# Routed experts: the first layer as one plain fp32 product in place of three fp32r products

### What does this kernel compute?

```python
x = _ln(hidden_after_attn, ln2_weight, ln2_bias).reshape(-1, H)
...
padded_tokens = jnp.zeros((N_EXP * cap + 1, H), x.dtype).at[slot].set(x[tok_id])[:-1]
...
exp_in = padded_tokens.reshape(N_EXP, cap, H)
act = jax.nn.gelu(jnp.einsum('ech,ehf->ecf', exp_in, moe_w1), approximate=False)
exp_out = jnp.einsum('ecf,efh->ech', act, moe_w2).reshape(N_EXP * cap, H)
weighted = exp_out * padded_probs[:, None].astype(exp_out.dtype)
moe = jnp.zeros((N, H), exp_out.dtype).at[padded_ids].add(weighted)
```

### Which lines change?

The split of rows and weights on VectorE goes, with its four tiles. The scaled rows are written in fp32 to a tile that holds two experts, and each hidden block is one fp32 matmul of the loaded weights with these rows. The compiler puts a plain fp32 product on TensorE as two matmuls (L1981: 64 products in the program, 128 matmuls in the profile).

```diff
@@ -510,10 +510,8 @@
-        xe, ide, xeT = Fm("xe", [P, 2, CT, RW]), Fm("ide", [P, 2, CT], I32), Fm("xeT", [P, T])
-
-        xh, xl = Fm("xh", [P, 2, CAP], F32R), Fm("xl", [P, 2, CAP], F32R)
-        w1h, w1l = Fm("w1h", [P, 2, HID], F32R), Fm("w1l", [P, 2, HID], F32R)
+        xe, ide = Fm("xe", [P, 2, CT, RW]), Fm("ide", [P, 2, CT], I32)
+        xeT = Fm("xeT", [P, 2, CAP])
@@ -1338,20 +1336,8 @@
                         dve.wait_ge(G_hp, NJ * G_ROUNDS.passed("h", it, ahead, "h", e - 2, c))
-
-                        xe_c = xeT[:, 0:n * P]
-                        own.link(v.tensor_scalar(xe_c, bank[6 + (3 * e + c) % 2][:, 0:n * P], lnc[:, 2:3], lnc[:, 3:4],
-                                                 ALU.mult, ALU.add))
-                        if c == 0:
-
-                            dve.wait_ge(G_w[e], it * 32 + 32 * (1 + ahead))
-                            dve.wait_ge(G_hp, NJ * G_ROUNDS.passed("h", it, ahead, "h", e - 2, 2))
-                            own.link(v.tensor_copy(w1h[:, e, :], gw1[:, e, :]))
-                            own.link(v.tensor_tensor(w1l[:, e, :], gw1[:, e, :], w1h[:, e, :].bitcast(F32), ALU.subtract))
-                        cols = slice(n0 * P, (n0 + n) * P)
-                        own.link(v.tensor_copy(xh[:, e, cols], xe_c))
-                        v.tensor_tensor(xl[:, e, cols], xe_c, xh[:, e, cols].bitcast(F32), ALU.subtract).then_inc(G_ts, 1)
-                        dve.wait_ge(G_ts, G_ROUNDS.passed("t", it, ahead, "t", e, c))
+                        v.tensor_scalar(xeT[:, e, n0 * P:(n0 + n) * P], bank[6 + (3 * e + c) % 2][:, 0:n * P],
+                                        lnc[:, 2:3], lnc[:, 3:4], ALU.mult, ALU.add).then_inc(G_ts, 1)
@@ -2047,10 +2031,8 @@
                             pe.wait_ge(G_hs, NJ * G_ROUNDS.passed("h", it, False, "h", e1, c1) - (NJ - 1 - m))
 
-                            for i, (w_, x_) in enumerate(((w1h, xh), (w1l, xh), (w1h, xl))):
-                                ins = t_.matmul(bank[m][:, 0:n * P], w_[:, e, m * P:(m + 1) * P],
-                                                x_[:, e, n0 * P:(n0 + n) * P], start=(i == 0), stop=(i == 2))
-                            ins.then_inc(G_hp, 1)
+                            t_.matmul(bank[m][:, 0:n * P], gw1[:, e, m * P:(m + 1) * P], xeT[:, e, n0 * P:(n0 + n) * P],
+                                      start=True, stop=True).then_inc(G_hp, 1)
```

More of the change, by code:

```diff
@@ L1365, in _ @@
             with dve.Fori(0, EXP // 2) as it:
-                own.loop(it, 2 * (2 * 3 + 2))
                 dve_round_g(it, False)
-            own.end_loop(EXP // 2)
             dve.wait_ge(F_xo, 1)
```

### What does the profiler show before the change?

The page is one execution under the profiler, slowest core; times in us unless marked ns, Lnnn a source line. Parts: engine busy times, 40 slices in busy tenths (PEclk is TensorE's granted clock), DMA queues, the critical chain, the costliest instruction groups (busy, mean ns, idle before and its releaser), DMA issues.

```text
span 1282.1 us, 20416 instructions
## 1 busy us (share of the span) xinstructions
PE 1038.1 (81%) x6180; PEld 701.3 (55%) x6180; DVE 731.3 (57%) x1565; ACT 591.2 (46%) x1155; POOL 527.5 (41%) x601
## 2 busy tenths in 40 slices
PE   7699999867999899899999958755577775799960
PEld 4355544565656566565656535443444553699950
DVE  6677750124566566556656533888774456744445
ACT  6555554203555455555656536433256544234410
POOL 3200000346354343535431211888621756966650
PEclk9899999997999899999999969877797878799985
DMA  4011112341010000000001039200010111123216
GB/s 122 33 66 65 65 49 65 127 152 34 18 26 18 18 19 24 18 17 23 20 18 26 1 68 182 72 1 0 1 33 9 50 31 57 35 94 93 79 44 179
DMA packets 64153, 65.85 MB, mean 51 GB/s; under 512 B 7586, under 2 KB 53100, under 8 KB 62032
## 3 DMA queue, kind: packets, MB, share of 16 engines
q1 hardware_dynamic: 49488, 53.47, 15.4%
q0 software_dynamic: 4608, 6.61, 1.6%
q10 hardware_dynamic: 9984, 4.80, 1.4%
HBM read 29.90 MB, written 29.43 MB: 46 GB/s over the span
## 4 chain that ended last, share of the span: by engine, by line
PE 46%; DVE 17%; ACT 4%; issue 4%; DMA 2%; POOL 2%; DVEq 0%; SPq 0%; ACTq 0%; POOLq 0%
PE banks L1830 8%; PE banks L1844 7%; PE banks L1858 6%; PE banks L2059 5%; PE banks L2051 4%; PE banks L1890 4%; DVE B_mneg L1051 3%; PE banks L1981 2%; PE banks L1832 2%; DVE D_dmx L1154 2%; PE banks L1934 1%; DVE D_gun L1196 1%; DVE D_pr L1164 1%; DMA F_back<-y_dram 1%; DVE D_sc L1179 1%
## 5 line engine op out<-in xcount | busy, mean ns | idle before, releaser
L1051 DVE TENSOR_REDUCE B_mneg<-banks 128x2 f32<-128x256 f32 (+3 forms) x256 | 210.2, 824 | 169.4 <-PE banks L1832 160.6
L1513 ACT ACTIVATE B_pt<-banks 128x1024 f32<-128x1024 f32 (+3 forms) x256 | 180.2, 705 | 139.7 <-PE banks L1844 137.2
L720 POOL TENSOR_SCALAR_AFFINE_SELECT B_pt<-B_pt 128x512 f32<-128x512 f32 x128 | 81.2, 634 | 267.3 <-ACT B_pt L1513 265.8
L1830 PE MATMUL banks<-B_kp,B_qt 128*128 128x384 f32 (+3 forms) x512 | 172.3, 397 | 1.0 <-PEq L133 0.5
L1844 PE MATMUL banks<-B_qt,B_kp 128*128 128x256 f32 (+3 forms) x512 | 143.8, 363 | 9.6 <-DVE B_mneg L1051 6.3
L1830 PEld LDWEIGHTS banks<-B_kp,B_qt 128*128 128x128 f32 x512 | 101.4, 200 | 63.3 <-ACT B_pt L1513 38.0
L1832 PE MATMUL banks<-B_mask_q,B_identb 128*128 128x128 bf16 x512 | 117.0, 234 | 0.0
L1858 PE MATMUL banks<-B_pt,B_vp 128*32 128x512 f32 (+3 forms) x1024 | 96.6, 449 | 6.4 <-issue 5.8
L893 POOL DMA_INDIRECT y_dram<-F_yo,F_ide x80 | 81.5, 1018 | 48.4 <-DVE F_yo L1360 24.9
L1582 ACT ACTIVATE D_pr<-banks,D_dmx 128x512 f32<-128x512 f32 x64 | 44.0, 687 | 113.4 <-DVE D_dmx L1154 113.3
L851 POOL DMA_INDIRECT rows_dram<-F_xs,F_rowi x64 | 63.6, 994 | 76.2 <-DVE F_xs L1232 43.9
(11 more groups left out here) (267 smaller groups left out, 2164.8 us busy)
## 6 DMA issues: line engine op xcount, KB each, us to landing
comb_dram<-C_comb SPq DMA_DIRECT2D x8, 1024.0 KB, 3.8
C_cst<-comb_dram SPq DMA_DIRECT2D x8, 1024.0 KB, 4.8
B_kp<-B_kt SPq DMA_DIRECT2D x128, 64.0 KB, 2.0
rows_dram<-D_zeros SPq DMA_DIRECT2D x8, 645.0 KB, 16.9
F_xe<-rows_dram SPq DMA_DIRECT2D x8, 645.0 KB, 3.9
C_w<-w_in SPq DMA_DIRECT2D x16, 256.0 KB, 2.8
y_dram<-D_zeros SPq DMA_DIRECT2D x2, 2048.0 KB, 18.4
F_gw<-mw_in SPq DMA_DIRECT2D x16, 256.0 KB, 2.9
```

What stands on the lines that cost most here:

```text
L720: g.affine_select(out=w, in_=w, compare_op=ALU.is_ge, fill=0.0, base=0, pattern=[[0, G], [1, P]], channel_multiplier=-1).then_inc(B_md, 1)
L1051: v.tensor_reduce(mneg[:, g % 2, qt, 2 * hp:2 * hp + 2], banks2[pair_of_banks(item)][:, :, 0:(qt + 1) * P], X, ALU.max, negate=True).then_ ...
L1513: a.activation(pt[:, 2 * hp:2 * hp + 2, PT_AT[kt]:PT_AT[kt] + w], banks2[pair_of_banks(item)][:, :, 0:w], ACT.Exp).then_inc(B_ex, 1)
L1830: t_.matmul(dst, qt1[:, g % 2, qt * P:(qt + 1) * P], kp[:, g % NG, 2 * hp + h, 0:(qt + 1) * P], start=True, stop=False)
```

### How fast was the old version?

| what | value |
|---|---|
| time, median of 3 runs | 1282.16 us (1281.31 to 1283.78) |
| the profiled execution: its time / its span | 1283.86 us / 1282.1 us |
| TensorE matmul busy, whole span | 1038.1 us (81%) |
| VectorE / ScalarE / GpSimd busy, whole span | 731.3 / 591.2 / 527.5 us |
| 1131 to 1165 us (two experts): TensorE / VectorE / ScalarE / GpSimd busy | 34.00 / 16.17 / 13.77 / 20.82 us |
| granted TensorE clock, 1131 to 1165 us | 1.00 |
| 1232 to 1282 us: TensorE / VectorE busy | 6.25 / 25.55 us |

### What was predicted before the run?

TensorE was taken to bound the experts' stage. Dearer fp32 products added 14.9 us and the splits gone ahead of the first expert saved 5.4, so +9.5 us: 1291.7 us, range 1288 to 1296.

### Faster or slower?

Slower: a run takes 0.66% more time than it did.

The changed kernel takes 1290.88 us (median of 9 runs, 1288.03 to 1295.66) beside 1283.03 us for the kernel before (median of 10 runs): 7.85 us slower, ratio 1.0066 with a 95% interval of 1.005 to 1.0083. The profiled execution took 1288.86 us and its span is 1287.1 us.

The account below looks back on a forecast made before the run.

Parts of the forecast that it names:

- the cost of the products: First-layer products of the experts on TensorE: plain fp32 adds 1.57 us for 8 experts and 0.33 for 7, 14.9 us.
- the low clock at the start: First few microseconds of products on TensorE: the low clock should cost the same after the change as before.
- fp32 costs 0.88 us for 512 columns: First-layer products on TensorE: eight of 512 columns per expert take 7.04 us in place of 5.47.
- the splits cost 5.4 us ahead of the first expert: Ahead of the first expert TensorE waits for VectorE's four splits; without them the first product starts 5.4 us earlier.
- splits inside the loop are free: Inside the experts' stage VectorE has slack, so taking the splitting off it there is off the path.
- the last expert's small chunk lies beside the row scatters: End of the eighth expert: row scatters set the end, so the small chunk's 0.33 us counts for 7 experts only.

### Why was the prediction right?

It held in direction, range and mechanism. Of its terms, the cost of the products was too large by 1.7 us, and the low clock at the start, taken to cost the same in both kernels, cost 0.6 us less: 13.2 - 5.4 - 0.6 = 7.2 us in place of 14.9 - 5.4 = 9.5. The forecast was 1291.7 us, 9.5 us slower than 1282.16; measured were 1290.88 us, 7.85 us slower than the kernel before in the same runs, and in the traces 7.2 us from the first row scaling of the experts to the end. That the forecast and the measured time lie only 0.8 us apart is in part luck: the kernel before ran 0.9 us slower in the later runs than in those that the forecast started from.

**The main cause.** TensorE bounds the experts' stage, and a plain fp32 product takes longer there than three fp32r products. One expert's hidden product takes 6.87 + 1.73 = 8.60 us in place of 5.47 + 1.44 = 6.91, and the expert's period grows from 16.92 to 18.62 us, with TensorE busy for 37.24 us of 37.24 at full granted clock. With three fp32r products of the same rounded operands in the changed kernel's order and row tile (the low parts left out, the weight copy all that remained of the splits), the period was 16.94 us and the time 1279.30 us, 3.92 us under the kernel before. So the slower period is the product's alone.

**Why fp32 is dearer than three fp32r.** By the chains, 512 columns take 5.47 / 24 = 0.228 us for an fp32r matmul and 256 columns 1.44 / 12 = 0.120 us: about 0.42 ns a column and 0.012 us fixed. The plain fp32 product is split in two matmuls, of 6.87 / 16 = 0.429 us for 512 columns and 1.73 / 8 = 0.216 us for 256: about 0.83 ns a column and 0.003 us fixed (0.005 us by the second layer's matmuls of 128 columns, 0.112 us each). Each of the two takes twice the time of an fp32r matmul a column, so the product costs as much streaming as four fp32r products. The Trainium skill, page "FP8 and Floating Point Precision", section TensorE Precision Notes, says that true fp32 takes four passes through the array; the times in the traces agree (2 x 0.83 = 1.66 ns a column against 4 x 0.42 = 1.68). With four fp32r products of the rounded operands in place of three the period was 19.23 us and the time 1296.03 us: four fp32r products, each with its fixed part, are dearer than the plain product by 0.6 us an expert, so the plain product costs no more than four passes. Three products, with the splitting beside TensorE, are cheaper than either.

**The step that fp32 costs 0.88 us for 512 columns: mis-sized.** It is 6.87 / 8 = 0.859 us. The 0.88 came from a chain piece in the attention that consists of a single product and ends in a wait for it, and from scaling a matmul of 128 columns by four, which multiplies its fixed part by four too. That these two make up the 0.02 to 0.03 us is likely, but no run tried it. The forecast added 1.57 + 0.33 = 1.90 us an expert; measured are 1.70. Over eight experts, with the last one's small chunk left out, that is 14.9 us forecast and 8 x 1.40 + 7 x 0.29 = 13.2 us measured.

**The step that the splits cost 5.4 us ahead of the first expert: right.** The way from the first row scaling's start to the first product shrank from 6.92 to 1.56 us, by 5.36. With the four splits put back beside plain fp32 products, and nothing reading them, TensorE waited 9.21 us on the last of them again and the kernel took 1296.38 us, 4.6 us over the changed kernel by the medians and 6.2 to 6.4 by the traces.

**The step that splits inside the loop are free: right.** With them back VectorE was busy for 15.95 us of two experts in place of 7.57, and two experts took 37.24 us either way.

**The step that the low clock at the start costs the same: off by 0.6 us.** The first expert's large chunks took 7.60 us before against 5.47 later, 2.13 us lost; in the changed kernel 8.36 against 6.87, 1.49 us lost. The piece in the chain of the kernel before:

```profile
1100.76 7.60 PE banks L2051 x24
```

TensorE's first turns ahead of the first expert in the changed kernel:

```profile
1086.72 1.97 PE L2021 MATMUL banks<-ident,F_xe 128*128 128x128 f32 x8 [7.80 <-DMA F_xe<-rows_dram]
```

The granted clock in two windows from the first product at 1093.02 us (window, its length, busy us and count of TensorE's matmuls and weight loads, VectorE, ScalarE and GpSimd, granted clock, DMA share, GB/s):

```profile
1093.00:1096.00 3.00, 3.00 (x6) 1.44 (x5) 0.74 (x2) 0.60 (x1) 3.00 (x4) 0.50 0.02 5
1096.00:1101.00 5.00, 5.00 (x13) 2.09 (x11) 0.00 (x0) 3.21 (x6) 4.92 (x6) 1.00 0.00 0
```

The clock fell while TensorE waited 7.80 us for the rows: it was 1.00 in the last matmuls before that wait (1077.0 to 1079.7 us) and 0.50, the level of 1.2 GHz, in the eight turns behind it (1086.7 to 1088.7 us). It stayed there through the next wait of 3.84 us and for 3.0 us of products; then came 2.4 GHz. The changed kernel on the other chip lost 1.65 us. With the splits put back beside the same products 2.34 us were lost, and with three and four fp32r products without the splits 2.47 and 2.41. So this term is 1.5 to 2.5 us; both traces of the changed kernel have the least of it, but what sets it is not shown.

**The step that the last expert's small chunk lies beside the row scatters: right.** In both chains the path leaves TensorE after the eighth expert's first second-layer chunk, and what follows takes 51.72 and 51.57 us. It is a narrow thing: in the changed kernel VectorE's copy of the second chunk, whose second layer stands behind the small chunk's products on TensorE, ended only 0.06 us before GpSimd was done with the first chunk's scatters. With four fp32r products, 0.6 us an expert dearer, the path did run through the small chunk.

**What stays open.** The changed kernel's runs lie between 1287.1 and 1296.4 us, wider than the kernel before's 1281.3 to 1287.5. Its two traces (1288.86 and 1287.12 us) differ by 2.0 us ahead of the experts, in identical instructions, and by 0.3 us behind. No trace of one of its longer executions exists. Their mean granted clock does not settle it: on the first chip the three longest have 0.908 or 0.909 and the others 0.911 to 0.914, on the second the longest has 0.913, as have shorter ones. In the traces of the two kernels that split everything the first row scaling starts at 1093.84 and 1093.63 us, in those of the others VectorE reaches this stage at 1089.69 to 1091.70 us; the medians of the runs show no such pattern, and one trace of most kernels is too few to tell.

### What carries over to other kernels?

Where TensorE bounds a stage, count passes: a plain fp32 product cost as much as four fp32r passes here, and three fp32r products with high and low parts beat it as long as another engine splits beside TensorE. The price of the splitting is not its busy time in the loop (8.4 us for two experts, all hidden) but its first instance, where TensorE had nothing else to do; that is the part worth moving or shortening. Take the price of a matmul from a dense run of the same width: the isolated one gave 0.88 us here and the narrow one scaled up 0.89, where the dense run took 0.859.

### What was not expected of the hardware?

The fixed part of an fp32r matmul is larger than that of a plain fp32 one: about 0.012 us against 0.003 us by the widths above. Over one expert's twelve products that makes up about 0.5 us (12 x (4 x 0.012 - 2 x 0.003)) of the 0.6 us by which four fp32r products are dearer than one fp32 product. Why it is larger is open; no run tried it.

The four splits took far longer ahead of the first expert than in the loop. With the splits put back beside plain fp32 products, the groups of VectorE's instructions from the second expert on (line, engine, operation, tile, count | busy us, mean ns | idle before):

```profile
L1347 DVE CAST F_w1h<-F_gw 128x512 fp32r<-128x512 f32 x6 | 2.6, 427 | 1.3 <-DVE F_xeT L1342 1.3
L1348 DVE TENSOR_TENSOR F_w1l<-F_gw,F_w1h 128x512 fp32r<-128x512 f32 x6 | 4.2, 692 | 0.2
L1342 DVE TENSOR_SCALAR F_xeT<-banks,D_lnc 128x512 f32<-128x512 f32 x12 | 9.7, 806 | 8.9 <-PE banks L2034 8.9
```

The weight copy took 1.26 us at the start against 0.427, the subtraction 1.41 against 0.692, while the scaling, which reads PSUM, took 0.81 in both places. At the start GpSimd ran its eight products (L874) beside them, 9.47 us with the splits there and 8.02 us without. The Trainium skill, page "SBUF — State Buffer", section Who interferes with whom, says that VectorE and GpSimd share a pair of SBUF ports, held by one of them at a time, and that they contend when VectorE copies or casts in its two-port mode, or reads two SBUF inputs while GpSimd reads SBUF. The rows fit that, though no run took GpSimd's work away. Just before, a VectorE scaling of only 128 x 32 elements took 8.23 us and ended at 1091.25 us in the changed kernel, where GpSimd's eight sums (L867) ended at 1091.22: it lay on the path of every kernel here, before and after. That it waited for GpSimd is read from these two ends and not shown by a run.
